# Pre-norm attention and gated FFN on 8 cores: scores paired ahead of the dealt projections, values behind them, and half of each chunk's projections dealt into its own slot

### What is the reference?

```python
# per layer; x is [16, 2048, 1024], 16 heads of 64, hidden 3072
h = layernorm(x, eps=1e-5)
q, k, v = h @ Wq, h @ Wk, h @ Wv            # per head
a = softmax(causal(q @ k.T / 8)) @ v        # 2048 x 2048 per head, causal
y = h + heads(a) @ Wo
x = x + layernorm(y, eps=1e-3) * gamma + beta
z = layernorm(x, eps=1e-5)
x = x + (silu(z @ wg.T) * (z @ wu.T)) @ wd.T   # integer weights / 127
```

### Which lines change?

- A pair of tiles becomes: both scores, the portion of `FILL`, both values of the pair before (two tiles back instead of four).
- VectorE does the masks ahead of the portion's evictions.
- Of each chunk's projections, heads pairs 4 to 7 of q and k and the second half of v (`q4`..`q7`, `k4`..`k7`, `v4`..`v7`, `nq1`, `nk1`, `s1`) are done in the chunk's own slot, in its first half; only the first halves are done in the slot before. Chunk 7 thus has 12 groups of projections that chunk 0's start had. The bound on the scores is computed in two halves; q's ring shrinks from 14 to 8 buffers, that of `an` grows from 12 to 16.
- The transposes of a chunk are done in the slot before it, and the scaled input `zb` is written by VectorE instead of GpSimd.
- The row sums' logarithm is written back into `p5`, and the next chunk's values wait for the exponential of it as well.
- At the start the semaphores are cleared by four engines instead of one, the weights' loads are issued behind the first two tiles of x and by halves, the constants come in two pieces, and ScalarE does one logarithm ahead.
- The FFN's gate and up weights are loaded alternately, and in other portions.

```diff
-QRING = 14
-ARING = 12
+QRING = 8
+ARING = 16
-FILL = [... """q0 q1 q2 b0 b1 q3 b2 b3 q4 b4 b5 nq0 b6 b7 w0 w1 q5 q6 q7 w2 w3
-k0 nq1 k1 k2 w4 w5 k3 k4 nk0 w6 w7 k5 k6 k7 v0 v1 nk1 v2 v3 v4 v5 v6 v7 t0 t1 t2 t3 s0""".split()]
+FILL = [... """q4 q5 q6 q7 k4 nq1 b0 b1 k5 b2 b3 k6 b4 b5 k7 b6 b7 v4 nk1 w0 w1
+v5 v6 s1 v7 t0 t1 t2 t3 w2 w3 q0 q1 q2 q3 w4 w5 k0 nq0 k1 k2 k3 w6 w7 v0 nk0 v1 v2 s0 v3""".split()]
...
+def chunk_of(g, kind, i):
+    if kind in ("b", "w"):
+        return g - 1
+    if kind == "t":
+        return g + 1
+    if kind in ("q", "k", "v"):
+        return g if i >= 4 else g + 1
+    return g if i == 1 else g + 1
...
 # TensorE, scores(step)
                 if step == first_step(g):
-                    all_emptied(GROUP_NO[g - 1, "s", 0])
+                    all_emptied(GROUP_NO[g - 1, "v", 3])
+                elif (pr, tau) == (4, 0):
+                    all_emptied(GROUP_NO[g, "v", 7])
 # TensorE, values(t)
                     if pr == 0 and g > 0:
-                        pe.wait_ge(S.sln, g)
+                        pe.wait_ge(S.inv, g)
 # TensorE, the loop
                     scores(step)
-                    if step >= 4:
-                        values(step - 4)
-                        values(step - 3)
                     scores(step + 1)
                     for kind, i, lo, hi in portion:
                         fill(g, kind, i, lo, hi)
+                    if step >= 2:
+                        values(step - 2)
+                        values(step - 1)
 # VectorE, the loop
-                if m < NDUO:
-                    g = TILE_OF[2 * m][0]
-                    for kind, i in ended(g, m - first_step(g) // 2):
-                        after(g, kind, i)
                 for t in (2 * m - 2, 2 * m - 1):
                     ...  # the masks
+                if m < NDUO:
+                    g = TILE_OF[2 * m][0]
+                    for kind, i in ended(g, m - first_step(g) // 2):
+                        after(g, kind, i)
 # ScalarE, the end of a chunk (now ahead of the exponentials of the pair of tiles)
-                        a.activation(lns[:], p5[:], ACT.Ln).then_inc(S.sln, 1)
+                    a.activation(p5[:], p5[:], ACT.Ln).then_inc(S.sln, 1)
-                        a.activation(inv[:], lns[:], ACT.Exp, scale=-1.0).then_inc(S.inv, 1)
+                    a.activation(inv[:], p5[:], ACT.Exp, scale=-1.0).then_inc(S.inv, 1)
 # GpSimd, the start
-            for i in range(8):
-                g_.dma_start(heads_of(wq, i), dwq[i, :, :]).then_inc(d_w[i], 16)
...
+            g_.wait_ge(d_x0[1], 16)
+            for half in range(2):
+                for i in range(4 * half, 4 * half + 4):
+                    g_.dma_start(heads_of(wq, i), dwq[i, :, :]).then_inc(d_w[i], 16)
+                for i in range(4 * half, 4 * half + 4):
+                    g_.dma_start(heads_of(wk, i), dwk[i, :, :]).then_inc(d_w[8 + i], 16)
+                for i in range(4):
+                    g_.dma_start(wv[:, half, 2 * i:2 * i + 2, :].rearrange("p a b -> p (a b)"),
+                                 dwv[4 * half + i, :, :]).then_inc(d_w[16 + 4 * half + i], 16)
```

More of the change, by code:

```diff
@@ L78, with here, normed @@
 TILE_OF = [(g, pr, tau) for g in range(NCH) for pr in range(8) for tau in range(ntiles(g))]
-def here(g, kind):
+def chunk_of(g, kind, i):
     if kind in ("b", "w"):
-        return 1 <= g <= NCH
+        return g - 1
     if kind == "t":
-        return 0 <= g + 2 < NCH
-    return 0 <= g + 1 < NCH
+        return g + 1
+    if kind in ("q", "k", "v"):
+        return g if i >= 4 else g + 1
+    return g if i == 1 else g + 1
+def here(g, kind, i):
+    return 0 <= chunk_of(g, kind, i) < NCH
+def normed(g):
+    return 1 <= g <= NCH
 def portions(g):
-    items = [(k, i, TICKS[k]) for k, i in FILL if here(g, k) or g >= 6 or (g == 0 and k == "w")]
+    items = [(k, i, TICKS[k]) for k, i in FILL]
     if g < 0 or g >= NCH:
@@ L110, in portions @@
     return out
-PORTIONS = {g: portions(g) for g in range(-2, NCH + 1)}
+PORTIONS = {g: portions(g) for g in range(-1, NCH + 1)}
 def ended(g, m):
@@ L123, in on_act @@
     return kind in ("q", "k", "v") and (g < 0 or g % 4 < 2 or (g % 4 == 2 and kind == "v"))
-GROUPS = [(g, k, i) for g in range(-2, NCH + 1) for k, i in FILL if here(g, k)]
+GROUPS = [(g, k, i) for g in range(-1, NCH + 1) for k, i in FILL if here(g, k, i)]
 GROUP_NO = {key: f + 1 for f, key in enumerate(GROUPS)}
@@ L149, in vent, with seq_of, norm_no @@
     return 4 + t if t < 4 else 16 + t
+def seq_of(c, kind, i):
+    return 16 * c + 8 * (i // 4) + (4 if kind == "k" else 0) + i % 4
+def norm_no(c, kind, i):
+    return 4 * c + 2 * i + (1 if kind == "nk" else 0)
+NORMS = sorted(((norm_no(chunk_of(g, k, i), k, i), (g, k, i)) for g, k, i in GROUPS if k in ("nq", "nk")))
 def build_program():
@@ L182, in build_program @@
     qb = at("qb", [128, QRING, 512], BF16, 139264)
[L183 to L194, removed]
+    an = at("an", [128, ARING, 512], BF16, 147456)
+    gam = at("gam", [128, D], F32, 163840)
+    bet = at("bet", [128, D], F32, 167936)
+    xin = at("xin", [128, D], F32, 172032)
+    zb = at("zb", [128, 4, D], BF16, 176128)
+    xr = [at("xr%d" % i, [128, D], F32, 184320 + 4096 * i) for i in range(3)]
+    yb = at("yb", [128, D], F32, 196608)
+    z2b = at("z2b", [128, D], BF16, 200704)
+    pb = [at("pb%d" % i, [128, 2, 512], BF16, 202752 + 2048 * i) for i in range(NPB)]
+    inv = at("inv", [128, 512], BF16, 210944)
+    sqb = at("sqb", [128, 4, 512], BF16, 211968)
     cb = at("cb_s", [128, 1384], BF16, 217088)
@@ L198, in build_program @@
     small = at("small", [128, 118], F32, 220448)
-    spots = ([2048 * i for i in range(24)] + [131072 + 2048 * i for i in range(4)]
+    spots = ([2048 * i for i in (0, 1, 2, 3, 8, 9, 10, 11, 16, 17, 18, 19)]
+             + [2048 * i for i in (4, 5, 6, 7, 12, 13, 14, 15, 20, 21, 22, 23)] + [131072 + 2048 * i for i in range(4)]
              + [65536 + 1024 * e for e in (0, 8, 2, 4, 12, 14, 22, 26)]
@@ L278, in build_program, with _ @@
         with nc.Block() as blk0:
+            every = list(S) + d_w + d_x0
             @blk0.vector
             def _(v0):
-                for sem in list(S) + d_w + d_x0:
+                for sem in every[0::4]:
                     v0.sem_clear(sem)
+            @blk0.scalar
+            def _(a0):
+                for sem in every[1::4]:
+                    a0.sem_clear(sem)
+            @blk0.sync
+            def _(y0):
+                for sem in every[2::4]:
+                    y0.sem_clear(sem)
+            @blk0.gpsimd
+            def _(g0):
+                for sem in every[3::4]:
+                    g0.sem_clear(sem)
         block = ent(nc.Block())
@@ L311, in fill @@
             def fill(g, kind, i, lo, hi):
-                if not here(g, kind):
+                if not here(g, kind, i):
                     return
@@ L319, in fill @@
                     w = wq if kind == "q" else wk
-                    if lo == 0 and g == -1:
+                    if lo == 0 and g <= 0 and chunk_of(g, kind, i) == 0:
                         pe.wait_ge(d_w[i + (8 if kind == "k" else 0)], 16)
                     if lo == 0 and (kind, i) == ("q", 0):
-                        all_emptied(GROUP_NO[g - 1, "t", 3])
+                        all_emptied(GROUP_NO[g, "t", 3])
                     project(lambda dc: w[:, i, dc, :], lambda dc: zt[:, dc, :], lo, hi, bank)
@@ L350, in fill @@
                 elif kind == "s":
-                    pe.wait_ge(S.vs, n("vs", 6))
-                    pe.matmul(bank[:, 0:16], neg16, bexp, start=True, stop=True).then_inc(S.fmm, 1)
+                    pe.wait_ge(S.vs, n("vs", 4 if chunk_of(g, kind, i) % 4 else 3))
+                    pe.matmul(bank[:, 0:8], neg16, bexp[:, 8 * i:8 * i + 8], start=True,
+                              stop=True).then_inc(S.fmm, 1)
                 elif kind == "t":
-                    if lo == 0 and g == -2:
-                        pe.wait_ge(S.zd0, i + 1)
-                    elif lo == 0:
+                    if lo == 0:
                         pe.wait_ge(S.zd, 4 * (g + 1) + i + 1)
@@ L404, in values @@
                 last.then_inc(S.av, 1)
-            for g in (-2, -1):
-                for kind, i, lo, hi in PORTIONS[g][0]:
-                    fill(g, kind, i, lo, hi)
+            for kind, i, lo, hi in PORTIONS[-1][0]:
+                fill(-1, kind, i, lo, hi)
             for g in range(NCH):
@@ L418, in _ @@
                         fill(g, kind, i, lo, hi)
-            for t in range(NSTEP - 4, NSTEP):
+                    if step >= 2:
+                        values(step - 2)
+                        values(step - 1)
+            for t in range(NSTEP - 2, NSTEP):
                 values(t)
@@ L497, in stats1, with z_of @@
                 norm_sums(bns[0], mv1[t % 4], S.st1)
+            def z_of(c, i):
+                t = 4 * c + i
+                v.wait_ge(S.r1, t + 1)
+                if c > 0:
```

(140 more changed lines are left out.)

72 lines of the change are left out of this document (26 added, 46 removed).

### What does the profiler show before the change?

The page is one execution under the profiler, slowest core; times in us unless marked ns, Lnnn a source line. Parts: engine busy times, 40 slices in busy tenths (PEclk is TensorE's granted clock), DMA queues, the critical chain, the costliest instruction groups (busy, mean ns, idle before and its releaser), DMA issues.

```text
span 2365.3 us, 32791 instructions; the slowest of 8 cores (2350.3 to 2365.3 us)
## 1 busy us (share of the span) xinstructions
PE 2086.4 (88%) x11216; PEld 871.3 (37%) x11216; DVE 736.4 (31%) x1268; ACT 873.6 (37%) x1210; POOL 398.5 (17%) x297
## 2 busy tenths in 40 slices
PE   4888888998987888888877399999999999999999
PEld 1333332333332333233222144444444444444444
DVE  2234534434446454451334211211111111111111
ACT  1355565676753456557774111111111111111110
POOL 5432323223223332232022100000000000000000
PEclk9999998999998989999988699999999999999999
DMA  8500211101101111015456502010110102020201
GB/s 179 105 28 19 85 32 41 68 19 41 60 26 65 61 63 46 10 67 85 86 113 106 147 1 90 1 67 23 45 45 29 62 10 81 1 89 1 85 1 45
DMA packets 47965, 131.52 MB, mean 56 GB/s; under 512 B 5312, under 2 KB 5440, under 8 KB 47808
## 3 DMA queue, kind: packets, MB, share of 16 engines
q1 hardware_dynamic: 32688, 101.80, 12.3%
q0 software_dynamic: 15120, 27.62, 7.7%
HBM read 115.07 MB, written 41.94 MB: 66 GB/s over the span
## 4 chain that ended last, share of the span: by engine, by line
PE 80%; DVE 7%; issue 4%; ACT 4%; DMA 3%; POOL 1%; DVEq 0%; ACTq 0%; SPq 0%; POOLq 0%
PE p L306 18%; PE s L446 14%; PE s L452 14%; PE p L464 14%; PE s L375 7%; PE p L396 6%; PE p L401 5%; ACT pb L710 3%; DVE small L478 2%; DVE pb L627 2%; DMA xr<-x 1%; DVE yb L531 1%; DVE an L521 1%; DMA xin<-x 1%; PE p L432 1%
## 5 line engine op out<-in xcount | busy, mean ns | idle before, releaser
L710 ACT ACTIVATE pb<-s,small 128x1024 bf16<-128x1024 f32 (+3 forms) x640 | 602.0, 983 | 406.5 <-PE p L401 396.8
L446 PE MATMUL s<-z2t,fw 128*128 128x512 bf16 x1536 | 364.5, 380 | 11.0 <-ACT z2t L732 11.0
L452 PE MATMUL s<-z2t,fw 128*128 128x512 bf16 x1536 | 363.1, 379 | 0.0
L464 PE MATMUL p<-fw,hb 128*128 128x512 bf16 x1536 | 336.2, 379 | 0.0
L396 PE MATMUL p<-pb,vb 128*64 128x512 bf16 (+3 forms) x1280 | 242.2, 376 | 99.0 <-DVE pb L627 98.7
L747 ACT ACTIVATE sg<-s 128x512 f32<-128x512 f32 x192 | 114.6, 597 | 540.5 <-PE s L446 540.5
L640 DVE TENSOR_TENSOR hb<-sg,s 128x512 bf16<-128x512 f32 x192 | 132.1, 688 | 568.2 <-PE s L452 542.1
L375 PE MATMUL s<-qb,kb 64*128 64x512 bf16 (+3 forms) x1280 | 238.2, 368 | 36.9 <-ACT pb L710 29.8
L401 PE MATMUL p<-pb,cb_s 128*64 128x512 bf16 (+3 forms) x1280 | 231.9, 366 | 0.0
L446 PEld LDWEIGHTS s<-z2t,fw 128*128 128x128 bf16 x1536 | 150.0, 98 | 192.6 <-issue 13.9
L452 PEld LDWEIGHTS s<-z2t,fw 128*128 128x128 bf16 x1536 | 150.4, 98 | 181.7 <-issue 0.8
(11 more groups left out here) (62 smaller groups left out, 1338.7 us busy)
## 6 DMA issues: line engine op xcount, KB each, us to landing
xr<-x SPq DMA_DIRECT2D x35, 512.0 KB, 4.1
x<-xr SPq DMA_DIRECT2D x32, 512.0 KB, 2.7
xf<-x SPq DMA_DIRECT2D x32, 512.0 KB, 3.3
o<-xf SPq DMA_DIRECT2D x32, 512.0 KB, 2.6
xin<-x SPq DMA_DIRECT2D x29, 512.0 KB, 3.3
z<-z2b SPq DMA_DIRECT2D x32, 256.0 KB, 2.4
zi<-z SPq DMA_DIRECT2D x32, 256.0 KB, 3.6
fw<-wg POOLq DMA_DIRECT2D x24, 256.0 KB, 19.8
```

Source lines behind the costliest of these rows:

```text
L446: last = pe.matmul(gbank[hc % 2], wg[hc][:, 128 * dc:128 * dc + 128], z2t[c % 2][:, dc, :], start=(dc == 0), stop=(dc == 7))
L452: last = pe.matmul(ubank[hc % 2], wu[hc][:, 128 * dc:128 * dc + 128], z2t[c % 2][:, dc, :], start=(dc == 0), stop=(dc == 7))
L464: last = pe.matmul(dbank[j % 2][:], hb[:, hc, 128 * t:128 * t + 128], wd[hc][:, 512 * half:512 * half + 512], start=(hc == 0), stop=(hc == ...
L710: a.activation(pb[step % NPB][:, :, 0:w], spair[step % 2][:, :, 0:w], ACT.Exp, bias=bias[g % 2][:, pr:pr + 1], scale=0.125).then_inc(S.ex, 1)
```

### How fast was the old version?

| | |
|---|---|
| time, median of 3 runs | 2403.81 us (2379.69 to 2595.41) |
| the profiled execution's own time | 2366.87 us |
| its span (slowest core) | 2365.3 us; the 8 cores 2350.3 to 2365.3 |
| granted TensorE clock, mean of the core | 0.953 |
| busy: PE, ACT, DVE, POOL | 2086.4, 873.6, 736.4, 398.5 us |

### What did the forecast say?

TensorE was taken to set attention's pace, with waits chiefly for masks, and ScalarE's exponentials chunk 7's. 75 + 20 + 8 + 12 - 10 = 105 us off 2366.9 gives 2262; the forecast said 2255 us, range 2205 to 2325.

### Did it help?

New time over old: 0.936, so faster.

| | before | after |
|---|---|---|
| time | 2369.75 us, the lowest of 4 runs (the others 2379.69, 2403.81, 2595.41) | 2218.02 us median (2214.84 to 2239.5, 4 runs) |
| ratio, 95% interval | | 0.936 (0.925 to 0.947) |
| time on a second chip | 2370.07 us | 2217.86 us, ratio 0.937 (0.935 to 0.939) |
| profiled execution, its slowest core's span | 2366.87 us, 2365.3 us | 2239.5 us, 2237.9 us |
| core 0: span, granted clock | 2359.9 us, 0.955 | 2207.3 us, 0.980 |

The kernel is 6.4% faster, some 152 us. That is counted from the lowest time of before, 2369.75 us; two later sets of seven runs had medians of 2370.89 and 2370.07 us.

A forecast was written before the change was run, and what follows sets the result against it.

The forecast's parts named there:

- The masks' term: Attention with projections dealt in: 75 of TensorE's 98.7 us of waits for VectorE's masking of diagonal tiles go.
- may gain a little: Attention stages: the granted clock, 0.91 to 0.95, may gain a little with fewer gaps; no us in the sum.
- freed buffers: Attention: some 15 of 29.8 us of waits for the exponential go with freed probability buffers; 8 counted, part being the same idle time.
- Chunk 7: End of attention: about 20 of TensorE's 36 idle us take the projections moved there from before the first score.
- The start: Before the first score: earlier first transpose (28.9 us before) and weights for only half the projections needed give 12 us.
- Given back: Attention: a new chunk's values wait for the whole reciprocal and VectorE scales 28 tiles, costing 10 us.
- The rival: Mask wait moves to VectorE's new work and 15 new boundaries cost 3 us each: 2410 us; chance of slower 0.03.

### Why was the prediction right, and where its terms were off?

The forecast was 2255 us in a range of 2205 to 2325, faster with a chance of 0.88; measured were 2218 us, from about 2370. Direction and range held, and so did the main cause, but none of the five terms of the sum came out as priced.

**The main cause is the place of the masks on VectorE.** VectorE runs its program in order. Before, it took the evictions and norm work of a portion ahead of the masks that TensorE's next values needed, and TensorE waited 98.7 us for them in 58 waits. With the masks alone put first, nothing else changed, the kernel took 2231.6 us instead of 2370.9: 139 of the 152 us of the whole change. With only the masks put back behind the evictions in the changed kernel, it took 2369.2 us in its one run: no gain at all is left without that step.

**The masks' term was 75 us; it measured 139.** The wait itself went nearly whole (98.7 to 8.0 us), and as idle time the term was sized well: 81 us of it went. What was missed is the clock, named in the prediction as something that "may gain a little". Timeline and windows of the kernel before on core 0, around one of the waits:

```profile
718.18 2.33 PE L306 MATMUL p<-wo_s,an 128*128 128x512 bf16 x10
...
724.78 0.41 PE L396 MATMUL p<-pb,vb 128*64 128x512 bf16 x2 [3.51 <-DVE pb L627]
...
726.34 2.64 PE L306 MATMUL p<-zt,wk_s 128*128 128x512 bf16 x6
```

```profile
722.00:724.00 2.00, 0.00 (x0) 0.00 (x0) 1.79 (x5) 0.00 (x0) 1.97 (x1) 1.00 0.00 0
724.00:726.00 2.00, 1.22 (x10) 0.55 (x10) 1.93 (x3) 0.50 (x1) 0.38 (x1) 0.84 0.00 0
726.00:728.00 2.00, 2.00 (x6) 0.60 (x7) 0.00 (x0) 1.47 (x2) 0.00 (x0) 0.50 0.00 0
```

Ten matmuls of 512 columns take 2.33 us ahead of the wait; TensorE then stands for 3.51 us while VectorE is busy, 1.79 us of the 2 from 722 to 724, with norm work ahead of the mask; the granted clock falls from 1.00 to 0.50 (from 2.4 to 1.2 GHz), and six such matmuls take 2.64 us. With the masks first, the clock in chunks 1 to 6 rose from 0.90 to 0.96 to between 0.98 and 1.00, and on core 0 the gain of 135.9 us is 81.0 us of idle time (275.1 to 194.1) and 54.9 us of busy time for the same instructions. The sum had nothing for the latter. An estimate of it can be had from the mean clock: the span times one less the clock is 106 us before and 44 us with the masks first, a fall of 62 us where 54.9 were measured. That the clock falls behind a wait matches the Trainium skill, page "TensorE: Matmul & The Clock Gate", section "What's actually happening", which says that the throttled state is the default and activity releases it. That the clock's share is caused by these waits is read from the traces, in which both go together (a mean clock of 0.955 with 98.7 us of mask waits, 0.980 with 8.0, and 0.952 with 133.5 where the masks were put back); no run held the one and moved the other.

**Both scores side by side, counted as 8 us for freed buffers, brought 14.4 us**, from 2231.6 to 2217.2, together with the portion ahead of the values and the shorter lag. The forecast had the wrong reason for most of it. The wait for the exponential hardly moved (30.0 to 25.9 us); TensorE's busy time fell by 28.6 us for the same matmuls. The timeline of before and then of after, starts and matmul counts:

```profile
643.77 0.38 PE L396 MATMUL p<-pb,vb 128*64 128x512 bf16 x2
643.99 0.38 PE L401 MATMUL p<-pb,cb_s 128*64 128x512 bf16 x2
...
644.31 0.39 PE L375 MATMUL s<-qb,kb 64*128 64x512 bf16 x2
644.63 0.61 PE L306 MATMUL p<-wv_s,zt 128*128 128x512 bf16 x2
```

```profile
542.28 0.60 PE L422 MATMUL s<-qb,kb 64*128 64x512 bf16 x4
542.82 1.04 PE L350 MATMUL p<-zt,wk_s 128*128 128x512 bf16 x4
```

From their start to that of the next work, one tile's scores (two matmuls) hold TensorE for 0.32 us and two tiles' for 0.54, not 0.64. Two value matmuls that are followed by others of their shape take 0.22 us (643.77 to 643.99), and the last two before the scores 0.32. So about 0.10 us go at each change of shape, however much work stands between two changes. Cutting each portion in two, which adds such a change in 265 pairs, added 38 us of busy time, some 15 of it the clock's; the remaining 23 are 0.09 us each. The Trainium skill, page "TensorEngine Tiling (Array Packing)", section "Key Properties", says that changing the tiling mode drains TensorE. These runs agree in that each change costs time. Full shapes, 64-row scores and 64-column values are three modes, and 4 changes in a pair of tiles became 3. A portion stands between in 275 of the 320 pairs, so about 28 us were to be had, and 28.6 us of busy time went. Only 14 came through, because core 0's idle time rose by 12.8 us in return: the values now come earlier behind their exponentials and waited 12.7 us more, 8.7 of it for masks, and the projections waited 4.6 us more for the evictions of v, while the scores waited 9.1 us less.

**Chunk 7, counted as 20 us, gave about half.** TensorE's 36 us of idle time in 160 us of it were taken to be free for the 12 groups of projections moved in. Of these 36 us, 9.3 were waits for masks, which the masks' term had counted already. With the masks first and the changed pair of tiles but the old list of projections, chunk 7 took 149.5 us; in the whole change, with the moved groups, 158.9. So 20 us of work cost 9.4 us. The moved work does not simply fall into the idle time. Where a portion of five matmuls stands in a pair of tiles, TensorE's own work lasts longer than ScalarE's two exponentials, and ScalarE waits for the scores. The scores of two pairs in a second profiled execution of the whole change, and the exponentials behind them:

```profile
1060.01 0.61 PE L422 MATMUL s<-qb,kb 64*128 64x512 bf16 x4
...
1060.55 1.25 PE L350 MATMUL p<-wo_s,an 128*128 128x512 bf16 x5
1060.56 2.12 ACT L781 ACTIVATE pb<-s,small 128x1024 bf16<-128x1024 f32 x2 [0.59 <-PE s L422]
...
1062.71 0.61 PE L422 MATMUL s<-qb,kb 64*128 64x512 bf16 x4
...
1063.26 2.12 ACT L781 ACTIVATE pb<-s,small 128x1024 bf16<-128x1024 f32 x2 [0.59 <-PE s L422]
```

From one pair's scores to the next 2.70 us pass, and the profile shows no idle time of TensorE in them; the exponentials take 2.12, and ScalarE is idle for 0.59 instead of the 0.19 us that the chunk's tail showed before. Over chunk 7, TensorE's idle time fell only from 31.9 us (old list) to 22.3 (whole change; about ten matmul records are missing in each), while ScalarE's rose from 24.9 to 32.8: about half of the moved work went into idle time, the other half made the chunk longer.

**The start, counted as 12 us, brought 7.2 us on its own.** With the loop and the start changed and the old list kept, the kernel took 2210.0 us instead of 2217.2. The first transpose came 14 us earlier, the first score 8.5 us. Where the rest went was not isolated; the DMA engines' share is 0.95 over the first 60 us with the changed start.

**Given back, counted as 10 us of boundaries and VectorE work, was more, and it swallowed the dealing.** The new list of projections with all that goes with it (bound in two halves, transposes in another slot, scaling on VectorE, other rings, wait for the whole reciprocal, other loads of the FFN's weights) is the difference between the kernel with old list and changed start (2210.0 us) and the whole change (2217.9 us). It costs 7.8 us net, where the sum had 20 less 10 us of gain. It brings the first score 25.7 us forward and shortens chunk 0 by 7, and loses it all and more in the chunks behind: chunks 2 and 6 took 9 to 11 us longer than in the kernel with the old list, chunk 7 about 10. Part of that is waits for evictions by ScalarE and for the copy at a pair's end (50.7 us against 26.1 in the four main places, though 18.4 us of waits for exponentials and masks went in return), part TensorE work that moved between slots, such as 32 transposes into chunk 6. The split, the transposes in another slot and the scaling on VectorE were not run apart, so which of them costs most stays open.

**The rival**, that the mask wait merely moves to VectorE's new work, did not come: VectorE's busy time rose from 735 to 780 us, but the wait for its masks was 10.8 us in the end and the largest new wait for it, for the copy of a finished pair, 10.9 us.

The misses cancelled in part, and that the time stayed within the range, 13 us above its lower end, is partly luck: 105 us were summed, 152 measured; the clock's 55 us were left out, and the dealing and the start (20 and 12 us, less 10 given back) together brought about nothing.

### What carries over to other kernels?

Look for the engine that is not the bottleneck but runs two kinds of work in one order: put what the bottleneck needs next ahead of what it needs later. Price such a wait by more than its length: here taking away 91 us of short waits gave back 81 us of idle time and 55 us of busy time as well, so compare the granted clock of the stretch with that of an undisturbed one. And moving work into idle time of the main engine is not free where another engine sets the pace there: 20 us of projections cost 9 us in chunk 7, and the chunks before it grew too, so a change of several parts should be run part by part; with the list of projections left as it was the kernel took 2210.0 us, 7.8 less than the whole change.

### What did the runs show of the hardware?

- Behind a wait of 3.51 us TensorE's granted clock stood at 0.50 from 726 to 728 us, where it had been 1.00 before. With 98.7 us of such waits (58, on average 1.7 us, up to 3.6) the mean of attention's chunks was between 0.90 and 0.96; with 8.0 us of them it was between 0.94 and 1.00.
- A change between 64-row, full and 64-column matmuls costs TensorE about 0.10 us (two score matmuls hold it for 0.32 us, four for 0.54; two value matmuls for 0.22 before more of their shape and 0.32 before the scores).
- The FFN, where TensorE hardly waits, ran at a clock of 1.00 on all 8 cores before and after, and took 1023 to 1025 us on core 0 in every one of the kernels compared by chunks.
